# One graph layer on one core: edge sums shared seven and six a group in attention, eleven and ten in the LSTM

## What was changed

The 13 attention groups take seven and six edge steps in turn instead of seven each (85 instead of 91), and the first 11 LSTM groups take eleven and ten in turn instead of ten (116 instead of 110). In an attention group of six the steps stand behind q1, w11, w14, w17, w20 and w22; in an LSTM group of eleven, eight follow gates instead of seven. The plan of the other work stays. The rest of the diff computes the steps' numbers and the places of the group loads from the new lists.

```diff
--- before.py
+++ after.py
@@ -62,11 +62,11 @@
 FRONT_T = 7
 NROW = 7 * FRONT_T * P
 MIX_PRO = 4
-MIX_E = 7
+MIX_E = [7 - g % 2 for g in range(GROUPS + 1)]
 GNN_PRO = 3
-GNN_E = 10
-GNN_EARLY = 7
-MIX_SG = MIX_PRO + MIX_E * (GROUPS + 1)
+GNN_E = [11 - g % 2 for g in range(GROUPS - 1)]
+GNN_LATE = 3
+MIX_SG = MIX_PRO + sum(MIX_E)
 RING = 4
 OH = 4
 LEAD = 2
@@ -75,15 +75,14 @@
 EPS = 1e-5
 PRE = 16
 
-assert NSG == MIX_SG + GNN_PRO + GNN_E * (GROUPS - 1) and LEAD < OH and NROW >= N > NROW - P and N < BIG
+assert NSG == MIX_SG + GNN_PRO + sum(GNN_E) and LEAD < OH and NROW >= N > NROW - P and N < BIG
 
 
 def first_open_nodes():
 
     nodes = [0] * (MIX_SG + GNN_PRO)
-    for n in range(NSG - MIX_SG - GNN_PRO):
-        g, i = divmod(n, GNN_E)
-        nodes.append(GN * (g + 1 if i < GNN_EARLY else g + 2))
+    for g, count in enumerate(GNN_E):
+        nodes += [GN * (g + 1)] * (count - GNN_LATE) + [GN * (g + 2)] * GNN_LATE
     return nodes
 
 
@@ -637,10 +636,11 @@
 G_G2, G_LN2B, G_BFC = range(3)
 
 
-def mix_order(ns, next_ns, first=False, last=False):
-    plan = """q0 ln20 qphi0 q1 E ln21 qphi1 w10 den0 wlow0 divide0 w11 E wlow1 norm20 w12 den1 wlow2 divide1 norm21 w13 E wlow3
-              bias0 w14 wlow4 residual0 w15 E wlow5 residual1 w16 wlow6 w17 E wo0 wlow7 wo1 wo_sum0 wo_sum1 ln10 ln11 w20 E
-              norm10 norm11 w21 t0 w2_sum0 tlow0 w22 E t1 w23 w2_sum1 tlow1"""
+def mix_order(ns, next_ns, count, first=False, last=False):
+    plan = """q0 ln20 qphi0 q1 ln21 qphi1 w10 den0 wlow0 divide0 w11 wlow1 norm20 w12 den1 wlow2 divide1 norm21 w13 wlow3
+              bias0 w14 wlow4 residual0 w15 wlow5 residual1 w16 wlow6 w17 wo0 wlow7 wo1 wo_sum0 wo_sum1 ln10 ln11 w20
+              norm10 norm11 w21 t0 w2_sum0 tlow0 w22 t1 w23 w2_sum1 tlow1"""
+    after = {7: ("q1", "w11", "w13", "w15", "w17", "w20", "w22"), 6: ("q1", "w11", "w14", "w17", "w20", "w22")}[count]
     of_last = ("ln2", "norm2")
     of_next = ("q", "qphi", "den", "divide", "bias", "wo", "wo_sum", "ln1", "norm1", "t", "tlow")
     beyond = (("residual", 1), ("w2", 2), ("w2", 3), ("w2_sum", 1)) if ns < GS else ()
@@ -649,13 +649,13 @@
     order = []
     s = 0
     for word in plan.split():
-        what, part = word[:-1], int(word[-1]) if word != "E" else 0
-        if word == "E":
+        what, part = word[:-1], int(word[-1])
+        if not (first and what in of_last or last and what in of_next or (what, part) in beyond):
+            order.append((what, part))
+        if word in after:
             order.append(("edges", s))
             s += 1
-        elif not (first and what in of_last or last and what in of_next or (what, part) in beyond):
-            order.append((what, part))
-    assert s == MIX_E
+    assert s == count
     return order
 
 
@@ -740,7 +740,7 @@
         w2_raw = rows_sum[:].rearrange("p n j d -> p (n j d)")
 
         places = [(GS, GS, {"first": True})] + [(GS, GS, {})] * (GROUPS - 2) + [(GS, TAIL, {}), (TAIL, GS, {"last": True})]
-        orders = [mix_order(ns, next_ns, **place) for ns, next_ns, place in places]
+        orders = [mix_order(ns, next_ns, MIX_E[g], **place) for g, (ns, next_ns, place) in enumerate(places)]
 
         def position(what, g, s):
 
@@ -751,6 +751,9 @@
 
         def width(g):
             return (GS if g < GROUPS else TAIL) * SUB
+
+        def first_edges(g):
+            return MIX_PRO + sum(MIX_E[:g])
 
         @block.sync
         def _(sp):
@@ -786,14 +789,14 @@
                 n = width(g)
                 pool.dma_start(xs[:, :, :, 0:n], io["xs_dram"][:, :, :, g * GN:g * GN + n].bitcast(F32R)).then_inc(xs_in, 16)
 
+            loads = {first_edges(g) + 2: g + 2 for g in range(GROUPS - 1)}
             for t in range(MIX_SG + RING):
                 edges.gather(pool, t)
-                g, s = divmod(t - RING - MIX_PRO, MIX_E)
                 if t == 1:
                     load_split(1)
-                elif s == 2 and 0 <= g < GROUPS - 1:
-
-                    load_split(g + 2)
+                elif t - RING in loads:
+
+                    load_split(loads[t - RING])
 
         @block.scalar
         def _(act):
@@ -999,7 +1002,7 @@
                 ns, n = width(g) // SUB, width(g)
                 for what, s in orders[g]:
                     if what == "edges":
-                        edge_step(MIX_PRO + g * MIX_E + s)
+                        edge_step(first_edges(g) + s)
                     elif what == "qphi":
                         queries(g + 1, s)
                     elif what == "divide":
@@ -1155,7 +1158,7 @@
                         if s % 2:
                             last.then_inc(w2_ready, 1)
                     elif what == "edges":
-                        edges.sum_rows(pe, psG, MIX_PRO + g * MIX_E + s)
+                        edges.sum_rows(pe, psG, first_edges(g) + s)
 
 
 def rest_phase(nc, io, sb, psum, sem, accT, src_t, iota_w, flag_i, xs, w_rel, w_ih, w_fc, w_root, cols, rows):
@@ -1284,9 +1287,9 @@
     GATES = 3
     FPG = HM + GATES * HM
 
-    AFTER_GATE = (0, 2, 3, 5, 6, 8, 9)
+    AFTER_GATE = {7: (0, 2, 3, 5, 6, 8, 9), 8: (0, 1, 3, 4, 6, 7, 8, 9)}
     SPLIT_GATE = 10
-    assert len(AFTER_GATE) == GNN_EARLY and GNN_E - GNN_EARLY == 3
+    assert GNN_LATE == 3
     with ExitStack() as ctx:
         acc_s = sb(ctx, "acc_split", [P, 2, K2, GN], F32R)
         hx = sb(ctx, "hx", [P, 2, GN])
@@ -1332,18 +1335,19 @@
             return (GS if g < GROUPS else TAIL) * SUB
 
         def first_edges(g):
-            return MIX_SG + GNN_PRO + GNN_E * g
+            return MIX_SG + GNN_PRO + sum(GNN_E[:g])
 
         def order(g):
             late = {} if g == 0 else {-1: [("ln", 0), ("ln", 1), ("z", 0), ("z", 1)], 0: [("t", 0)], 1: [("t", 1), ("zsum", 0)],
                                       2: [("zsum", 1)]}
             out = late.get(-1, [])
-            last, with_edges = g == GROUPS, first_edges(g) < NSG
+            last, with_edges = g == GROUPS, g < len(GNN_E)
+            after_gate = AFTER_GATE[GNN_E[g] - GNN_LATE] if with_edges else ()
             edge = first_edges(g)
             for m in range(HM + 1):
                 for x in range(GATES if m < HM else 0):
                     out = out + [("gate", (m, x))]
-                    if with_edges and GATES * m + x in AFTER_GATE:
+                    if GATES * m + x in after_gate:
                         out = out + [("edges", edge)]
                         edge += 1
                     if GATES * m + x == SPLIT_GATE and not last:
@@ -1393,15 +1397,15 @@
                 n = width(g)
                 pool.dma_start(xs[:, :, :, 0:n], io["xs_dram"][:, :, :, g * GN:g * GN + n].bitcast(F32R)).then_inc(xs_in, 16)
 
+            loads = {first_edges(g + 1) - 2: g + 2 for g in range(len(GNN_E))}
             load_split(1)
             loaded = 1
             for t in range(MIX_SG + RING, NSG):
                 edges.gather(pool, t)
-                g, s = divmod(t - RING - MIX_SG - GNN_PRO, GNN_E)
-                if g >= 0 and s == GNN_E - 2:
-
-                    load_split(g + 2)
-                    loaded = g + 2
+                if t - RING in loads:
+
+                    load_split(loads[t - RING])
+                    loaded = loads[t - RING]
             for g in range(loaded + 1, GROUPS + 1):
                 load_split(g)
 
@@ -1476,7 +1480,7 @@
                 n = width(g)
                 sums = accT[:, :, g * GN:g * GN + n]
 
-                add_until(min(NSG, first_edges(g - 1) + GNN_EARLY) if g else MIX_SG + GNN_PRO)
+                add_until(NSG if g > len(GNN_E) else first_edges(g) - GNN_LATE if g else MIX_SG + GNN_PRO)
                 if done[0] > MIX_SG:
                     dve.wait_ge(edges.added, done[0])
                 if g:
```

## The computation

```
xn  = layernorm(x)                               # 6250 nodes x 256
agg = segment_sum(xn[src], dst)                  # 106250 edges, sorted by dst
h   = relu(agg @ W_rel + b_rel + xn @ W_root)    # "LSTM" branch, 512 wide
i, f, g, o = split(h @ W_ih.T + b_ih + b_hh)
gnn = (sigmoid(o) * tanh(sigmoid(i) * tanh(g))) @ W_fc + b_fc
mix = attention_and_feed_forward(xn)             # linear attention, 256 -> 1024 -> 256
x   = x + gnn + mix
out = x + mixture_of_two_experts(layernorm(x))
```

## Where the time went without the edit

| | before |
|---|---|
| median of 3 runs | 1810.94 us (1806.64 to 1811.08) |
| the profiled execution's own time | 1808.89 us |
| its span in the trace | 1806.8 us |
| mean granted TensorE clock | 0.944 |
| TensorE matmul busy | 1575.1 us, 87% of the span |
| VectorE busy | 1157.5 us, 64% |
| GpSimd busy | 1107.9 us, 61% |
| ScalarE busy | 717.1 us, 40% |
| gathers of the edge steps, on GpSimd | 832, 994 ns each |

### Profiler output for the unedited kernel

How to read it: one execution, slowest core, us unless ns; L and a number is a source line. 1 busy time by engine, 2 the same in 40 slices (tenths; PEclk the granted TensorE clock), 3 DMA queues, 4 the chain that set the end, 5 groups by cost and what they waited for, 6 DMA issues and landing times. The chain is left out here.

```text
span 1806.8 us, 30388 instructions
## 1 busy us (share of the span) xinstructions
PE 1575.1 (87%) x10606; PEld 1307.9 (72%) x10606; DVE 1157.5 (64%) x2830; ACT 717.1 (40%) x1343; POOL 1107.9 (61%) x1088
## 2 busy tenths in 40 slices
PE   3677688999899988099999999999999966999996
PEld 2556577777777777078888888888888855888885
DVE  5976688887788885324444455444454444999998
ACT  3545454545555553222232222322223324444442
POOL 3655777777777777257777676677664003566663
PEclk8889799999999998589999999999999987999998
DMA  5575545544444443534445444454443112111111
GB/s 188 186 246 203 172 137 148 165 139 145 140 136 137 141 131 111 189 104 135 139 141 158 138 137 145 123 158 143 133 147 101 35 32 79 32 45 46 46 46 47
DMA packets 129810, 226.91 MB, mean 126 GB/s; under 512 B 16041, under 2 KB 93839, under 8 KB 129423
## 3 DMA queue, kind: packets, MB, share of 16 engines
q0 software_dynamic: 53664, 134.71, 25.9%
q1 hardware_dynamic: 76015, 90.49, 15.2%
HBM read 179.82 MB, written 45.32 MB: 125 GB/s over the span
## 5 line engine op out<-in xcount | busy, mean ns | idle before, releaser
L588 POOL DMA_INDIRECT ring<-table_dram,src_t x832 | 827.1, 994 | 318.3 <-issue 238.9
L1617 PE MATMUL psF<-h_split,w_ih 128*128 128x500 f32 (+1 forms) x1872 | 434.0, 386 | 2.0 <-DVE h_split L1493 2.0
L1617 PEld LDWEIGHTS psF<-h_split,w_ih 128*128 128x128 f32 x1872 | 337.3, 189 | 63.2 <-DVE h_split L1493 2.5
L1861 POOL TENSOR_TENSOR hg_split<-hg,hg_split 128x500 fp32r<-128x500 f32 (+1 forms) x104 | 146.0, 1414 | 117.6 <-ACT hg_split L1889 117.5
L614 PEld LDWEIGHTS psG<-oh,ring 128*128 128x128 f16 x3328 | 100.0, 97 | 144.8 <-issue 137.2
L614 PE MATMUL psG<-oh,ring 128*128 128x40 f16 x3328 | 119.1, 181 | 95.6 <-issue 46.9
L1137 PE MATMUL psF<-x_split,w 128*128 128x500 f32 (+1 forms) x624 | 176.0, 429 | 0.0
L1974 PE MATMUL psF<-z_split,e 128*128 128x500 f32 (+1 forms) x624 | 149.0, 385 | 16.4 <-DVE z_split L1904 16.4
L1152 PE MATMUL psN<-w,ff_split 128*125 128x256 f32 x1200 | 156.1, 286 | 4.3 <-DVE ff_split L1017 2.6
L1152 PEld LDWEIGHTS psN<-w,ff_split 128*125 128x125 f32 x1200 | 146.5, 187 | 7.0 <-DVE ff_split L1017 3.8
L1985 PE MATMUL psN<-e,hg_split 128*125 128x512 f32 x400 | 144.0, 397 | 1.3
(11 more groups left out here) (196 smaller groups left out, 2756.7 us busy)
## 6 DMA issues: line engine op xcount, KB each, us to landing
ring<-table_dram,src_t POOLq DMA_INDIRECT x832
xs_dram<-xs_stage SPq DMA_DIRECT2D x12, 1024.0 KB, 5.1
xs<-xs_dram POOLq DMA_DIRECT2D x12, 1000.0 KB, 6.0
g_xs<-xs_dram POOLq DMA_DIRECT2D x12, 1000.0 KB, 10.3
xin<-in_x SPq DMA_DIRECT2D x7, 896.0 KB, 7.5
xng<-xn_dram SPq DMA_DIRECT2D x12, 500.0 KB
s_dram<-rows_sum SPq DMA_DIRECT2D x12, 500.0 KB
s1g<-s_dram SPq DMA_DIRECT2D x12, 500.0 KB
```

What stands on the lines that cost most here:

```text
L588: pool.indirect_dma_start(out=self.ring[:, t % RING, c, :], out_offset=None, in_=self.table[:, :], in_offset=bass.IndirectOffsetOnAxis(ap= ...
L1617: last = nc.tensor.matmul(psF[:, pos % F, 0:n], w_ih[:, wp, k, x * DH + m * P:x * DH + (m + 1) * P], h_s[:, xp, k, 0:n], start=(k == 0 and ...
L1861: pool.tensor_tensor(h_s[:, 1, m, 0:n], hx[:, m % 2, 0:n], h_s[:, 0, m, 0:n].bitcast(F32), ALU.subtract).then_inc(h_low, 1)
```

## On the chip

Change in run time: +0.83%.

| | before | changed |
|---|---|---|
| median of 5 runs | 1807.62 us (1806.02 to 1811.08) | 1824.39 us (1819.18 to 1825.74) |
| ratio, 95% interval | | 1.0083, 1.0062 to 1.0103 |
| span of the profiled execution | 1806.8 us | 1823.7 us |
| TensorE matmul busy | 1575.1 us | 1575.5 us |
| start of the LSTM's first edge step | 765.09 us | 765.12 us |

The kernel became slower by 0.8%. TensorE does the same work; the 17 us are waiting and slow products, and almost all of them lie between 765 and 1506 us. The two executions reach the LSTM at the same time, so attention gave nothing back in this one.

What follows compares the result with a forecast made beforehand. Attention was taken as bound by VectorE, the LSTM by TensorE at 100%. About 14 us more in the LSTM and 7 us less before it gave 1817 us against 1810.9, range 1806 to 1825 us.

Steps and rivals of the forecast that it cites:

- LSTM, the steps themselves: LSTM stage, TensorE at 100%: six added edge steps cost their full 0.40 us each, 2.4 us more.
- LSTM, the early second step: LSTM groups of eleven: second step behind gate 1 waits for VectorE's addition, 0.4 us in three, 2.5 in two; 6 us.
- LSTM, the first group: Opening LSTM group: the eighth step waits for its fourth gather's data on GpSimd, about 5.3 us more.
- Before the LSTM: Attention and the handover to the LSTM: fewer edge steps give about 7 us less together.
- VectorE's shorter chain: Six attention groups: 0.39 us less on VectorE each, 2.3 us, and about 1.5 fewer window-base loads, 1.5 us.
- the short last group and the handover: End of attention and passage to the LSTM, where GpSimd's gathers come last: may give 3 us less.

## Looking back

### Why the prediction was partly right

The forecast was 1817 us against 1810.9, some 6 us slower: 14 us more in the LSTM and 7 us less before it. The kernel took 1824.39 us against 1807.62, 17 us slower, at the very edge of the range of 1806 to 1825 us. In the profiled executions 17.2 us came between the LSTM's first edge step and the first expert product, and nothing was won before it. So the direction and the place of the loss were right, and its size was a third of what came.

The largest single cause, about half of the loss, stands as forecast: in LSTM groups of eleven the second edge step moved from behind gate 2 to behind gate 1, where it waits for VectorE's addition. With that one step put back, and all else as changed, the ratio fell from 1.0083 to 1.0045, the LSTM by 8.1 us, and every wait of this kind was gone. The rest of the loss is GpSimd's gathers, late in the first LSTM groups, and the steps themselves.

**LSTM, the steps themselves: the matmuls right, the whole too small.** 0.40 us each were forecast for six steps, and their matmuls took 0.41 us. But with the second step put back, groups of eleven that wait for nothing the trace shows still take 56.6 to 56.8 us, where groups of ten take 56.1. The rest of these 0.5 to 0.8 us lies in the products around the step; no run shows why.

**LSTM, the early second step: right place, too small.** 6 us were forecast: 0.4 us in three groups, 2.5 us in the two where VectorE reads window bases first. Groups 4, 6 and 8 gave back 0.5 us each when the step was put back, about as said. In groups 2 and 10 TensorE waited 2.47 and 2.82 us, as said, but the groups grew by 4.4 and 4.7 us beside their step: the product behind the wait took 4.52 us where 2.96 is usual, at a granted clock of 0.61. The sum had counted the wait and not the clock that falls behind it. With the loads of bases moved by three steps, the waits in groups 2 and 10 shrank to 0.45 and 0.27 us, and group 8, which got the load, waited 1.34.

The Trainium skill (TensorE: Matmul & The Clock Gate, "HAM oscillation — how this bites in real kernels") describes a matmul kernel in which TensorE waits for data behind every tile and starts each next tile at the lower clock. This trace shows the like in two groups, with 4.52 us against 2.96. But a wait of 2.65 us in group 2, measured with the first group at ten steps and the second at eleven, had a product at full clock behind it, 2.99 us, and the same wait of 2.7 us in attention was followed by a product of 3.07 us in one execution and of 4.25 us in another. So the fall is no certain cost.

**LSTM, the first group: size about right, spread and reach wrong.** 5.3 us more were forecast for gathers at its eighth step. The group's waits rose from 0.81 to 5.13 us, 4.3 us more, spread over five steps. But the forecast treated them as a matter of this group. With the eleven moved to the second group, that one took 60.4 us and nothing was won (1.0087). GpSimd starts the LSTM with the ring all but empty, needs 5.0 us a step, and a group of ten asks for one every 5.6 us: it gains little per group. With the second step back and eleven only from the third group on, 4.4 us more came back (ratio 1.0024), with 0.84 and 0.96 us of waits left in groups 2 and 3. Part of the empty ring is in the order of GpSimd's work, which the forecast did not look at: it first loads the next group's inputs, waits for TensorE until 780.69 us to do so, and starts gathering at 781.77 us, 13 us after three buffers had come free. What another order would bring was not run.

The Trainium skill (Perfetto Trace Analysis, "DMA Instruction — SWDGE (GPSIMD)") says that the end which the profile gives a DMA instruction of GpSimd is the end of writing descriptors and not of moving data. The trace agrees: in the first LSTM group TensorE started its eighth step 2.0 us after the end of that step's last gather.

**Before the LSTM: wrong.** 7 us less were forecast, 4 from VectorE's shorter chain and 3 from the short last group and the handover. In the profiled executions both kernels opened the LSTM at 765.1 us. Between two fixed products of attention (the first of the feed-forward's second layer, called w20, in the first and in the last full group) the chain did get shorter: six profiled kernels with this attention took 441.2 us on the mean, 438.8 to 444.8, against 444.1 in the one trace of before. The changed kernel's own execution happened to be the slowest of the six. The forecast had no term for what comes back: TensorE, earlier by a step, waits mostly 2.2 to 2.7 us for VectorE in groups of six, and the product behind can run at the lower clock. In the two executions in which none of these products inside the stretch did, it took 438.8 us, 5.3 less than before; with three of them slow it took 443.4 and 444.8. This is read from the order of six executions and not tested by an edit.

The step that failed outright is the handover: 3 us were forecast and none came, 79.7 to 81.0 us from the last full group's w20 product to the LSTM's first step, against 80.4. The gathers may run ahead by the four buffers of the ring and no more, so steps saved in earlier groups do not bring the last gather forward; what counts is how many are left behind that product, and the change left that number at nine. GpSimd's last unbroken run is 32 gathers with and without the change. A kernel that took one step away there (attention groups of six without the step behind w22, the third product of that layer) had 28 and needed 76.0 us; this is one execution.

With the second step back and eleven only from the third LSTM group on, 0.24% or some 4 us are left over the kernel before. The matmuls of the six steps are 2.5 us and the waits for gathers in groups 2 and 3 are 1.8 us; as executions of that kernel lie up to 6 us apart, no closer account is shown.

### What to carry to other kernels

A stage in which TensorE is hardly ever idle cannot take work for free, even work of 0.4 us: it pays the step, and then every wait that the step's new place brings. Before moving a step to an earlier place, look up in the timeline of the engine that frees its buffer at what time that happens, with the irregular work ahead of it (here a read of registers every fourth step). A ring of few buffers forgets time gained earlier, and a stage that opens with an empty ring and a supply only a tenth faster than the demand stays short for several groups.

### What the runs showed that was not expected

- A read of four window bases into VectorE's registers held VectorE for 1.0 to 2.5 us, not always the same: 2.06 and 2.46 us in front of the same kind of step in two groups of the changed kernel, and 0.99 us with the loads moved by three steps, where TensorE waited only 1.34 us.
- A wait of 2.5 us cost TensorE about 4 us in the LSTM of the changed kernel, 1.55 us of it through a product at a granted clock of 0.61. Waits of 1.61 and 1.72 us in the first group were followed by products at full speed, 2.96 us for one and 5.73 us for two.
- The same attention code took 438.8 to 444.8 us in six executions, more than the change was to bring there.
